# Edge attributes of a fused graph network: from three bf16 parts turned by a DMA transpose to two scaled fp16 parts turned on TensorE

**Profile.** How to read it: one execution, slowest core, us unless ns; L and a number is a source line. 1 busy time by engine, 2 the same in 40 slices (tenths; PEclk the granted TensorE clock), 3 DMA queues, 4 the chain that set the end, 5 groups by cost and what they waited for, 6 DMA issues and landing times.

```text
span 8156.2 us, 107306 instructions
## 1 busy us (share of the span) xinstructions
PE 4433.3 (54%) x30285; PEld 2990.5 (37%) x30285; DVE 3773.7 (46%) x9043; ACT 1152.7 (14%) x2456; POOL 2885.3 (35%) x2989
## 2 busy tenths in 40 slices
PE   6101101001048859967887566666676567657765
PEld 1000000000024439967887333333443444434443
DVE  5100000000049982544555565665666555545555
ACT  0000000000025530001112211111121211111110
POOL 1767777677740000000000233333323233343333
PEclk7555555555569979988888788878888788878887
DMA  3111111111113328865774877877777466656665
GB/s 95 41 24 35 33 32 33 32 28 32 32 61 114 106 88 355 325 270 209 280 286 176 198 201 195 213 197 192 204 207 193 110 172 166 168 147 167 166 161 153
DMA packets 1053516, 1202.47 MB, mean 147 GB/s; under 512 B 743652, under 2 KB 905060, under 8 KB 1015273
## 3 DMA queue, kind: packets, MB, share of 16 engines
q1 hardware_dynamic: 732508, 771.60, 31.4%
q10 hardware_dynamic: 224532, 309.74, 10.8%
q0 software_dynamic: 96256, 118.68, 6.9%
HBM read 746.66 MB, written 341.75 MB: 133 GB/s over the span
## 4 chain that ended last, share of the span: by engine, by line
PE 32%; another core or an unknown queue 11%; DVE 8%; issue 8%; DMA 3%; ACTq 1%; ACT 1%; DVEq 0%; SPq 0%; POOL 0%; POOLq 0%
PE psF L1035 12%; PE psF L1133 6%; PE psT L1133 4%; PE psM L1133 3%; DVE region L1934 2%; PE psB L1141 2%; DVE yT L1945 2%; PE psB L1062 2%; DMA region<-sorted_lines_scratch 1%; PE psF L1126 1%; PE psF L1055 1%; DMA sorted_lines_scratch<-staging 1%; DMA sorted_lines_scratch<-Z 1%; PE psM L1126 1%
## 5 line engine op out<-in xcount | busy, mean ns | idle before, releaser
L817 POOL DMA_INDIRECT sorted_edges_scratch<-staging,picks x1568 | 1534.4, 979 | 613.0 <-issue 481.5
L1582 DVE TENSOR_SCALAR region<-region 128x392 f16<-128x392 f16 x2352 | 597.0, 327 | 1456.6 <-remote 1346.6
L1133 PE MATMUL psF<-region 128*96 128x512 f16 x3288 | 867.5, 408 | 520.6 <-DVE region L1934 313.5
L1035 PE MATMUL psF<-region 128*128 128x192 f16 x12005 | 1004.2, 248 | 41.0 <-DVE region L1842 41.0
L1035 PEld LDWEIGHTS psF<-region 128*128 128x128 f16 x12005 | 1001.6, 99 | 42.8 <-issue 41.4
L887 POOL DMA_INDIRECT V<-group_scan_scratch,ends_u x600 | 606.1, 1010 | 1099.7 <-DMA group_scan_scratch<-region 892.7
L887 POOL DMA_INDIRECT H<-group_scan_scratch,ends_u x600 | 599.2, 999 | 1084.8 <-DMA group_scan_scratch<-region 836.3
L887 POOL DMA_INDIRECT Z<-group_scan_scratch,ends_u x100 | 97.5, 975 | 2298.1 <-DMA group_scan_scratch<-region 2180.2
L974 PE MATMUL psF<-region 128*128 128x392 f16 x1176 | 321.5, 386 | 967.9 <-issue 644.1
L1945 DVE TENSOR_TENSOR_SCAN yT<-region,yT,psF 96x512 f32<-96x512 bf16 x420 | 534.5, 1273 | 588.5 <-issue 295.8
L1133 PEld LDWEIGHTS psF<-region 128*96 128x96 f16 x3288 | 421.8, 131 | 906.5 <-DVE region L1934 362.8
(11 more groups left out here) (327 smaller groups left out, 4841.1 us busy)
## 6 DMA issues: line engine op xcount, KB each, us to landing
region<-adjacency_scratch SPq DMA_DIRECT2D x245, 1568.0 KB, 8.3
region<-sorted_lines_scratch SPq DMA_DIRECT2D x424, 512.0 KB
group_scan_scratch<-region ACTq DMA_DIRECT2D x836, 192.0 KB
adjacency_scratch<-region ACTq DMA_DIRECT2D x49, 1568.0 KB
sorted_attr_scratch<-staging ACTq DMA_DIRECT2D x110, 256.0 KB
staging<-in_edge_rows POOLq DMA_DIRECT2D x56, 476.0 KB
sorted_attr_scratch<-Z ACTq DMA_DIRECT2D x104, 256.0 KB
sorted_edges_scratch<-staging,picks POOLq DMA_INDIRECT x1568
```

Of the source, the lines that this page charges most:

```text
L817: nc.gpsimd.indirect_dma_start(raw_d[ph], bass.IndirectOffsetOnAxis(ap=picks[:, b, r:r + 1], axis=0), staging[:, b, r, :], None).then_inc( ...
L1035: last = nc.tensor.matmul(psF[r % 2][:, 0:PARTS * D], adj[:, r, t, :], parts[:, t, :, :].rearrange("p s d -> p (s d)"), start=(t == 0), st ...
L1133: last = nc.tensor.matmul(bank[0:D, :], parts[:, tile, part, :], hot[:, m % 2, t, cols], start=False, stop=(t == len(tiles) - 1 and part = ...
L1582: last = V_.tensor_scalar(hot_key[:, j % 4, c, :], place_h, own_key[:, buf, e:e + 1], None, ALU.is_equal)
```

**Timings so far.**

- time, median of 3: 8178.44 us (8172.45 to 8180.74)
- the profiled execution: 8157.96 us, span 8156.2 us
- mean granted TensorE clock: 0.747 of full speed
- busy, share of span: PE 54%, VectorE 46%, ScalarE 14%, GpSimd 35%
- ranking and scatter: 0 to about 2250 us
- build: about 2250 to 3000 us
- five products and the linear layers: about 3000 to 4400 us
- first maximum layer: about 4420 to 6410 us
- second maximum layer: about 6460 to 8150 us
- one matmul of a node message, L1133 psF: 867.5 us over 3288, 264 ns each
- one copy out of a slot, L1334: 477 ns
- DMA queue 1 / 10 / 0 (software): 31.4% / 10.8% / 6.9% of 16 engines' span

**Task.**

```python
def _egnn_conv(x, src, dst, edge_attr, W_msg, W_edge, W_root, b):
    msg = x[src] @ W_msg + edge_attr @ W_edge
    agg = jax.ops.segment_max(msg, dst, num_segments=x.shape[0])
    agg = jnp.where(jnp.isneginf(agg), 0.0, agg)
    return agg + x @ W_root + b
...
for each of five sums:   h = segment_sum((h @ W)[src] * norm[:, None], dst)   # layer 3 of them without norm
c1 = leaky_relu(_egnn_conv(h, src, dst, edge_attr, W1_msg, W1_edge, W1_root, b1))
c2 = leaky_relu(_egnn_conv(c1, src, dst, edge_attr, W2_msg, W2_edge, W2_root, b2))
x = x + c2
```

**Change tried.** Attributes are scaled by a power of two and cut into two fp16 parts, laid out as top, rest, top, rest over 128 columns. TensorE turns a unit with eight transposes into PSUM, ScalarE copies it to SBUF and stores it; the second layer loads it with a plain DMA. With 128 rows of weights the attribute message of a slot takes one matmul where it took two. The scale needs a bound on the attributes: during the build SyncE loads them all in 49 pieces and ScalarE sums their absolute values. In the build, three of every eight comparisons that serve two windows at once become two, one for each window. The node tables are cut in four pieces where they were cut in two, and the first tile of a product waits for one piece at a time. The diff, cut to its core:

```diff
+SPLIT_PAIRS = (1, 4, 6)
...
-        perm_d = nc.dram_tensor("sorted_attr_scratch", (LINES * UNIT, P), BF16, kind="Internal").ap()
+        attr_d = nc.dram_tensor("turned_attr_scratch", (UNITS + UR, P, UNIT), F16, kind="Internal").ap()
...
-        emats = sb("emats", [3 * DE, 2, D])
-        edge_w = sb("edge_w", [3 * DE, PARTS, D], F16)
+        emats = sb("emats", [P, 2, D])
+        edge_w = sb("edge_w", [P, 2, D], F16)
+        edge_scales = sb("edge_scales", [P, 2])
...
+        attr_chunk = [words(U, b * ATTR_CHUNK, ATTR_CHUNK) for b in range(2)]
+        attr_sums = words(U, 2 * ATTR_CHUNK, NT)
...
+        CUTS = [(0, 6), (6, 16), (16, 32), (32, NT)]
...
+                def load_attr(d, buf, after=True):
+                    if after:
+                        sp.wait_ge(e_summed, d - 1)
+                    sp.dma_start(attr_chunk[buf], attr_chunks_d[bass.ds(d, 1), :, :].rearrange("t p m -> p (t m)")
+                                 ).then_inc(e_at[buf], 16)
...
-            def load_unit(v, m):
-
-                sp.dma_start_transpose(attr_t[:, m, :].unsqueeze(1), perm_d[bass.ds(v * UNIT, UNIT), :]
-                                       ).then_inc(c_unit[m], 16)
+            def load_unit(v, m, i):
+
+                if i == 1:
+                    sp.dma_start(attr_t[:, m, :], attr_d[bass.ds(v, 1), :, :].rearrange("a q e -> q (a e)")
+                                 ).then_inc(c_unit[m], 16)
...
-                pe.wait_ge(s_rest, 2 * (k + 1))
 
             def product(k):
 
                 spread_scales(k)
+                first_tiles = [t0 for t0, _ in CUTS]
 
                 def tile(i, r, landed):
                     pe.wait_ge(s_at[r], landed)
                     pe.wait_ge(s_dev, i * RING + (NT * k + r + 1))
                     for t in range(NT):
+                        if r == 0 and t in first_tiles:
+                            pe.wait_ge(s_rest, len(CUTS) * k + first_tiles.index(t) + 1)
...
-                    for part in range(PARTS):
-                        nc.tensor.matmul(bank[0:D, :], edge_w[:, part, :], attr_t[0:3 * DE, m, cols],
-                                         start=(part == 0), stop=False)
+                    nc.tensor.matmul(bank[0:D, :], edge_w[:, 0, :], attr_t[:, m, cols], start=True, stop=False)
...
+                def turn_attr(v, v0, m):
+                    split = split_by[phase_of(v0)][0]
+                    pe.wait_ge(c_copied, v + 1)
+                    if v0 >= 2:
+                        pe.wait_ge(c_attr, v - 1)
+                    for r in range(8):
+                        last = nc.tensor.transpose(attr_banks[v0 % 2][:, r, :], split[:, m, r, :], ident_h)
+                    last.then_inc(c_turned, 1)
+
                 def step(u, u0, m, k_, gs, at, n):
                     for h in range(2):
                         messages(u, u0, m, k_, gs[h], h)
                         if u0 >= 1:
                             turn(u * 2 + (h - 2), h)
-
+                        if i == 0 and h == 0:
+                            turn_attr(u + 4, u0 + 4, m)
+
+                if i == 0:
+                    for v in range(4):
+                        turn_attr(v, v, v)
...
+                        if j == WPT // 2:
+                            act.wait_ge(e_at[buf], turn * 16 + 16)
+                            nc.scalar.activation(attr_chunk[buf], attr_chunk[buf], ACT.Abs,
+                                                 accum_out=attr_sums[:, bass.ds(d, 1)]).then_inc(e_summed, 1)
...
-                    nc.scalar.copy(split[:, m, :, 0:DE], raw[:, 1:9, 0:DE].bitcast(F32)).then_inc(c_top, 1)
-
-                def second_part(v, v0, m):
+                    nc.scalar.activation(split[:, m, :, :].rearrange("p r (a c) -> p r a c", a=2)[:, :, :, 0:DE],
+                                         raw[:, 1:9, 0:DE].bitcast(F32).unsqueeze(2).to_broadcast([P, 8, 2, DE]),
+                                         ACT.Copy, scale=edge_scales[:, 0:1]).then_inc(c_top, 1)
+
+                def copy_rest(v, v0, m):
                     split = split_by[phase_of(v0)][0]
-                    act.wait_ge(c_r1, v + 1)
-                    nc.scalar.copy(split[:, m, :, DE:2 * DE], cut_rest[:, m % 2, :, :]).then_inc(c_mid, 1)
-
-                def store_split(v, v0, m):
-                    split, line_parts = split_by[phase_of(v0)][0:2]
                     act.wait_ge(c_split, v + 1)
-                    act.wait_ge(c_own, v + 1)
-                    act.dma_start(perm_d[bass.ds(v * UNIT, UNIT), :].rearrange("(p r) c -> p (r c)", p=P),
-                                  split[:, m, :, :].rearrange("p r c -> p (r c)")).then_inc(c_put[m], 16)
+                    nc.scalar.copy(split[:, m, :, 3 * DE:P], split[:, m, :, DE:2 * DE]).then_inc(c_copied, 1)
+
+                def store_lines(v, v0, m):
+                    line_parts = split_by[phase_of(v0)][1]
+                    act.wait_ge(c_split, v + 1)
                     act.dma_start(lines_d[bass.ds(v, 1), :, :].rearrange("a k (p r) -> p (a k) r", p=P),
                                   line_parts[:, m, :, :]).then_inc(c_put[m], 16)
 
+                def keep_turned(v, v0, m, kept):
+                    act.wait_ge(c_turned, v + 1)
+                    if v0 >= UR:
+                        act.wait_ge(c_fwd, v * 2 - 6)
+                        act.wait_ge(c_kept[m], kept)
+                    nc.scalar.copy(attr_t[:, m, :].rearrange("q (p r) -> q p r", r=8), attr_banks[v0 % 2].rearrange("q r p -> q p r")
+                                   ).then_inc(c_attr, 1)
+                    act.wait_ge(c_attr, v + 1)
+                    act.dma_start(attr_d[bass.ds(v, 1), :, :].rearrange("a q e -> q (a e)"), attr_t[:, m, :]
+                                  ).then_inc(c_kept[m], 16)
...
                     if i == 0:
                         m7, k7 = (m + 7) % UR, k_ + (m + 7) // UR
-                        act.wait_ge(c_put[m7], k7 * 32)
+                        act.wait_ge(c_put[m7], k7 * 16)
+                        act.wait_ge(c_turned, u + 4)
                         first_part(u + 7, u0 + 7, m7, k7 * 32 + 32)
-                        second_part(u + 6, u0 + 6, (m + 6) % UR)
+                        keep_turned(u + 4, u0 + 4, m, k_ * 16 + 16)
                     for h in range(2):
                         if h == 0:
                             act.wait_ge(c_st[m % 2], half_count(i, m, k_) * 32 + 16)
@@ -1338,8 +1416,9 @@
                         act.dma_start(found_d[gs[h]][bass.ds(row, QUAD), :].rearrange("(p c) d -> p (c d)", p=P),
                                       found[:, m % 2, 4 * h:4 * h + 4, :].rearrange("p c d -> p (c d)")
                                       ).then_inc(c_st[m % 2], 16)
-                    if i == 0:
-                        store_split(u + 5, u0 + 5, (m + 5) % UR)
+                        if i == 0 and h == 0:
+                            copy_rest(u + 5, u0 + 5, (m + 5) % UR)
+                            store_lines(u + 5, u0 + 5, (m + 5) % UR)
...
-                        if j % PAIR == 0:
+                        if j // PAIR in SPLIT_PAIRS:
+                            places = place_h16[:, buf, j * READ:(j + 1) * READ].unsqueeze(1)
+                            at = j % PAIR * READ
+                            V_.tensor_tensor(hot_src[:, j // PAIR % 4, :, at:at + READ], place_rep[:, :, 0:READ],
+                                             places.to_broadcast([P, P, READ]), ALU.is_equal)
+                        elif j % PAIR == 0:
...
-                for half, (t0, t1) in enumerate(NODE_HALVES):
-                    dve.wait_ge(s_cut, 2 * k + half + 1)
+                for n, (t0, t1) in enumerate(CUTS):
+                    dve.wait_ge(s_cut, len(CUTS) * k + n + 1)
                     V_.scalar_tensor_tensor(parts[:, t0:t1, 1, :], table[:, t0:t1, :], scales[:, 0:1],
                                             parts[:, t0:t1, 0, :], ALU.mult, ALU.subtract).then_inc(s_rest, 1)
...
-                whole = bn_a[0:3 * DE, :]
-                link(V_.tensor_scalar(whole, emats[:, i, :], scales[0:3 * DE, 0:1], None, ALU.mult))
-                link(V_.tensor_copy(edge_w[:, 0, :], whole))
-                link(V_.tensor_tensor(edge_w[:, 1, :], whole, edge_w[:, 0, :], ALU.subtract))
+                whole = bn_a[:, :]
+                link(V_.tensor_scalar(whole, emats[:, i, :], edge_scales[:, 1:2], scales[:, 0:1], ALU.mult, ALU.mult))
+                link(V_.tensor_copy(edge_w[:, 1, :], whole))
+                link(V_.tensor_copy(edge_w[0:2 * DE, 0, :], whole[0:2 * DE, :]))
+                link(V_.tensor_tensor(edge_w[2 * DE:P, 0, :], whole[2 * DE:P, :], edge_w[2 * DE:P, 1, :], ALU.subtract))
...
-                def first_rest(v, v0, m):
-                    split, raw = split_by[phase_of(v0)][0], raw_by[phase_of(v0)][m]
-                    dve.wait_ge(c_top, v + 1)
-                    V_.tensor_tensor(cut_rest[:, m % 2, :, :], raw[:, 1:9, 0:DE].bitcast(F32),
```

(107 more changed lines are left out.)

39 lines of the change are left out of this document (16 added, 23 removed).

**Outcome.** The kernel now needs 6.4% more time.

| | before | after |
|---|---|---|
| time, median | 8185.05 us (8147.0 to 8227.81, 10 runs) | 8716.57 us (8700.85 to 8736.23, 10 runs) |
| ratio | | 1.0643, 95% interval 1.0618 to 1.0669 |
| span of the profiled execution | 8156.2 us | 8721.5 us |
| last comparison of the build starts | 2945 us | 3010 us |
| from there to the last reduction of the fifth product | 1436 us | 1402 us |

What follows compares the result with a forecast made beforehand. The prediction saw two maximum layers hold 3680 of 8156 us with no engine filling them, and standstills following GpSimd's gathers. Terms -80 - 50 + 35 - 25 + 5 = -115 us gave 8063, stated as 8060 us, range 7780 to 8260.

Steps and rivals of the forecast that it cites:

- First layer, forecast -50 us: First maximum layer: less VectorE work and DMA load nearly cancelled by ScalarE's added copy and waiting transposes, -50 us.
- slower case: First layer: TensorE waits about 1.2 us per unit for ScalarE, +250 us; build +70; total about 8440; slower overall 0.24.
- Second layer, forecast -80 us: Second maximum layer: 418 slots each lose a 264 ns matmul, 110 us; plain load replaces DMA transpose; counted as -80 us.
- Build, forecast +35 us: Build: VectorE never idles, so splitting 147 pairs lengthens it, +15 to +70 us by speed per element; taken as +35.
- Products, forecast -25 us: Five products: the first tile overlaps the table cut, returning about 5 us in each, -25 us.
- Scale ahead of the first layer, forecast +5 us: Before the first maximum layer: the chain that computes the attribute scale adds about 5 us.
- Standstills: Maximum layers: stretches with TensorE, VectorE and ScalarE all still, taken to follow GpSimd's gather bursts, which the change leaves alone.
- fast case: Maximum layers: if transposing loads make the standstills long, several hundred us go, time near 7800 us; faster overall 0.70.

**Why the prediction was wrong: a copy needed four units later stood in a closed ring.**

**What set the time.** The forecast was 8060 us, 1.4% faster; the kernel took 8716.57 us against 8185.05, 6.4% slower (ratio 1.0643, 1.0618 to 1.0669). The cause is shown. In the first maximum layer TensorE's attribute transposes wait for ScalarE's 0.40 us copy of the rests, which puts the second fp16 parts in their second place among the 128 columns. In ScalarE's program that copy is the last of five pieces, and the first of the five waits for a turn that TensorE makes only after its previous attribute transposes. So the two engines wait for each other in a ring. With that copy moved to the head of ScalarE's step (the store of the lines moved with it), and the same work done, the kernel took 8152.39 us, 0.9889 of the kernel before (0.9855 to 0.9924), and the layer went from 2527 back to 1911 us (1905 before the change).

**First layer, forecast -50 us, measured +622 us: the step that failed.** The prediction saw that the new transposes stand behind the turn just ahead of them, and its slower case priced a wait of 1.2 us a unit, +250 us, for ScalarE's copy out of that turn and the copy behind it. Two things were wrong. It set the wait against savings in DMA and VectorE as if they could cancel. The DMA share did fall, from 0.73 to 0.44, and VectorE does a little less, but neither was a link of the ring, so they bought nothing. And it took the wait for one copy and its neighbour, where the ring goes back to the other turn of the unit. ScalarE's part of the ring is all it does for a unit: 0.48 + 0.73 + 0.99 + 0.48 + 0.40 = 3.08 us of work in five pieces. With the gaps between them 5.2 us pass, in a unit read from the trace, from the end of that earlier turn (5307.13) to the next transposes (5312.32). TensorE's own part, transposes, one slot's messages and the turn, follows in series.

A round took 9.5 to 10.1 us in place of 5.3 us with the copy moved, which over 209 units would make about 880 us more and not the 616 that the layer lost. The starts of the transposes say why. In the changed kernel 44 rounds are longer than 12 us and take 889 us together; with the copy moved 39 are, and they take 861 us. They hold the long standstills, which either kernel has. The other rounds average 9.3 us against 5.6 us, and they make nearly all of the difference. The copied data are used four units later; the depth of the buffers was there, but the place in the two programs took it away. The Trainium skill (PSUM — Partial Sum Buffer, section Engine vs sequencer instructions) states that the queue of ScalarE is strictly first in, first out and that matmuls start and complete in program order. By that rule the transposes and everything behind them wait for the copy, and the trace agrees: 944.8 us of idle time before the transposes.

The ring's length is the cost, not the load: with the copy of the turned attributes cut from 992 to 244 ns and the order kept, the layer went from 2527 to 2330 us, on an engine busy 17% of the span.

A slow clock was part of each round as well. Two stretches of the changed kernel, the first soon after a wait and the second 0.8 us behind it (the granted clock is the third number from the end):

```profile
5313.40:5316.20 2.80, 2.80 (x9) 1.37 (x8) 0.00 (x0) 0.00 (x0) 0.00 (x0) 0.54 0.49 168
5317.00:5318.90 1.90, 1.90 (x12) 1.17 (x11) 1.90 (x3) 0.87 (x2) 0.00 (x0) 1.00 0.24 90
```

In the first, mostly at the lower level of 1.2 GHz, matmuls of 512 columns start 0.43 us apart; in the second, at 2.4 GHz, eight of them take 1.89 us. Over the layer TensorE was busy for 1401 us, against 1218 us with the copy moved and the same instructions. By this estimate the clock's direct part is no more than about 183 of the 616 us.

What the prediction said of TensorE's work held: the eight transposes used up the matmuls saved, with 1218 us busy in the layer with the copy moved and 1217 before the change. The saving of 50 us did not come even without the ring (1911 against 1905 us). The slower case, 8440 us in all, named the right place, but it lay outside the prediction's own range (to 8260) and 277 us under the measured time.

**Second layer, forecast -80 us, measured -79 us in the profile.** It held in the mechanism: one matmul fewer per slot and a plain load. The size was not: TensorE's busy time there fell by 77 us (1133 to 1056), not by the 110 that 264 ns for each of 418 slots makes. The layer's own saving is less certain than the agreement of 80 and 79 looks: in the six other profiles with the change's second layer it took 1682 to 1703 us, so 24 to 45 us less than the 1727 us of the one profile before. Those six come from chips on which the kernel before took about 60 us longer in all and was not profiled, so the saving is not pinned down. How much of it comes from the matmul and how much from the load was not tried.

**Build, forecast +35 us, measured +65 us: two terms, one missing.** The splits were named and sized fairly: alone they moved the end of the build by 31 us (2962 to 2993). The pass over the attributes was priced at nothing. It costs 41 to 54 us alone, but not by ScalarE's work. It runs over SyncE, which issues its 512 KB loads in the same queue as the small loads of the keys. In the kernel with the pass and without splits SyncE issues no key load for 3.4 to 6.2 us from the issue of each attribute load, where before the change its trace shows no such break. VectorE then waits 34 us of 500 for keys, and TensorE's granted clock in that stretch is 0.84 in place of 0.96 (0.93 in the changed kernel, where VectorE waits 12.6 us). Whether the shared DMA engines add to this was not tried, nor was another queue for the attributes.

The two costs do not add: with splits and pass the build ended at 3010 to 3023 us. In 500 us of it VectorE made 1595 comparisons with the keys before the change, 1508 with the splits alone, 1465 with the pass alone and 1464 with both. A tile has 48, so it takes 15.0, 15.9, 16.4 and 16.4 us. So with the pass in place a tile takes the same time with the splits and without them, and taking the splits out of the changed kernel gave nothing (1.0646 against 1.0643). This fits a build that SyncE's loads pace once the pass is there; no run tested that by itself.

**Products, forecast -25 us, measured -34 us.** Right in mechanism: the first tile now starts after 0.82 us of VectorE's cut, and its reduction waits 1.80 us and not 7.61. The other profiles give -34 to -42 us.

**Scale ahead of the first layer, forecast +5 us, measured -8 us** (143 to 135 us between the products and the first scan). Why it became shorter was not tried.

**Standstills.** The prediction took them to follow GpSimd's gathers and gave a fast case of 7800 us if the transposing loads made them long. The second layer has no such load now, and ScalarE still waits 613 of 1620 us for something that the profile does not show (697 of 1690 before). The fast case falls. That the gathers cause the standstills was not tested.

**What the change is worth without its ring.** With the copy moved it is 1.1% faster than the kernel before (0.9889), and with neither pass nor splits 1.7% (0.9830); in the last, the bound on the attributes is a constant and not computed. That 1.1% lies near the 1.4% forecast does not confirm the forecast's terms. By the stages of the profiles the kernel with the copy moved has the build +76, the setup -10, the products -34, the first layer +6 and the second -45 us, -7 us in all (8149 against 8156 us). The gain of 1.1% shows only against the timings of the kernel before on the same chip, 8249 us, and where it arises is not shown, as that kernel was not profiled there.

**What to carry to other kernels.**

When a change puts a new hand-over between two engines, write down both programs in order and follow the semaphores round once. If engine A waits for B's piece that stands behind B's answer to A's latest work, the two run in turns, and the price per step is the sum of both parts, whatever their shares of busy time. Data made units ahead must be produced ahead in program order too: put such a piece ahead of the answers to the other engine's latest work. Savings on resources outside the ring are not to be set against it.

**What the runs showed of the hardware that was not expected.**

A comparison of 128x384 fp16 elements in rows of three is recorded as longer than one of 128x768 in rows of six. From the build after the change, 2400 to 2900 us (busy, mean of one, idle before):

```profile
L1658 DVE TENSOR_TENSOR region<-region 128x384 f16<-128x384 f16 x182 | 109.6, 602 | 0.0
L1662 DVE TENSOR_TENSOR region<-region 128x768 f16<-128x768 f16 x154 | 87.5, 568 | 0.0
```

The durations overlap with the next instruction, so they overstate the cost of a split:

```profile
2505.20 0.63 DVE L1658 TENSOR_TENSOR region<-region 128x384 f16<-128x384 f16 x1
2505.60 0.80 DVE L1666 TENSOR_SCALAR region<-region 128x392 f16<-128x392 f16 x3
2506.28 0.62 DVE L1658 TENSOR_TENSOR region<-region 128x384 f16<-128x384 f16 x1
2506.67 0.80 DVE L1666 TENSOR_SCALAR region<-region 128x392 f16<-128x392 f16 x3
2507.35 0.59 DVE L1662 TENSOR_TENSOR region<-region 128x768 f16<-128x768 f16 x1
2507.82 1.51 DVE L1666 TENSOR_SCALAR region<-region 128x392 f16<-128x392 f16 x6
```

From start to next start the short one takes 0.40 us and the long one 0.47, so half the elements saved only 15% of the time. A split pair with its six key comparisons takes 2.15 us (2505.20 to 2507.35), and a whole pair 1.86 us (2501.28 to 2503.14 in the same trace): 0.29 us a split, not the 0.64 us that the means suggest. Three of them in each of the 40 or so tiles built after the scatter ended make 35 us, near the 31 measured. Start to start is the price to use for back-to-back work.
